# A graph attention layer: probabilities taken up one slot later, and the output normalised on GpSimd

## The diff under test

Everything behind the loads of `pt` comes one slot later on every engine (`s.before()`): splitting `pt`, context, projection, residual, statistics, normalisation. `pt` gets three buffers instead of two, `x_bf` five instead of four, the values six instead of five, and there is one slot more at the end. The output is normalised on GpSimd by one operation, (resid - mean) * rstd; the shift on GpSimd and the ScalarE pass with it are gone. The transposes of the probabilities and the issue of the `pt` loads stay in their slots.

```diff
...
 QUADS, SIDE = 4, 32
 LOAD = 4
 RING = 4
-V_RING = 5
+V_RING = 6
+PT_RING = 3
+BF_RING = 5
 NEG = -9000000000000000.0
 EPS = 1e-05
 FLOAT_MAX = 3.4028234663852886e38
-FIRST, LAST = -8, GRAPHS + 5
+FIRST, LAST = -8, GRAPHS + 6
 
 QK_CHUNKS = ((("q", 0), ("k", 0), ("q", 1)), (("k", 1), ("q", 2), ("k", 2)))
 
...
 
     def qk(self):
         return -2 <= self.n < GRAPHS - 2
+
+    def before(self):
+
+        return Slot(self.n - 1)
 
     def half(self, d):
         return (self.j + d) % 2
...
         x_in = sb("x_in", [TOK, RING, HID])
         x_quad = sb("x_quad", [128, 2, LOAD * QUADS, CH * SIDE])
         xt = sb("xt", [128, 2, CH * TOK])
-        x_bf = sb("x_bf", [TOK, RING, HID])
+        x_bf = sb("x_bf", [TOK, BF_RING, HID])
         adj_in = sb("adj_in", [TOK, RING, TOK], U8)
         edge_bias = sb("edge_bias", [TOK, 2, TOK])
 
...
 
         turned = sb("turned", [TOK, 2, QUADS, HEADS * SIDE])
 
-        pt = sb("pt", [TOK, 2, QUADS * HEADS * SIDE])
+        pt = sb("pt", [TOK, PT_RING, QUADS * HEADS * SIDE])
         pt_hi = sb("pt_hi", [TOK, 2, HEADS * TOK], F32R)
         pt_lo = sb("pt_lo", [TOK, 2, HEADS * TOK], F32R)
         ctx_hi = sb("ctx_hi", [128, CH, TOK], F32R)
...
                     if s.after(0):
                         sp.wait_ge(edges_done, s.at(1))
                     sp.dma_start(adj_in[:, s.j, :], adj[s.at(4)]).then_inc(adj_loaded[s.j], 16)
-                if s.has(-5):
-                    sp.wait_ge(normed_done, s.at(-4))
-                    sp.dma_start(out[s.at(-5)], normed[:, s.half(1), :]).then_inc(stored[s.half(1)], 16)
+                if s.has(-6):
+                    sp.wait_ge(normed_done, s.at(-5))
+                    sp.dma_start(out[s.at(-6)], normed[:, s.half(0), :]).then_inc(stored[s.half(0)], 16)
                 if s.has(-1):
-                    r = s.half(1)
+                    r, to, old = s.half(1), s.at(-1) % PT_RING, s.at(-3) % PT_RING
                     sp.wait_ge(turned_done, s.at(0))
                     if s.after(3):
-                        sp.wait_ge(pt_loaded[r], s.turn(-3, 2, 64))
+                        sp.wait_ge(pt_loaded[old], s.turn(-3, PT_RING, 64))
                     sp.dma_start(moved[r], turned[:, r]).then_inc(blocks_out[r], 16)
                     sp.wait_ge(blocks_out[r], s.turn(-1, 2))
-                    if s.after(3):
-                        sp.wait_ge(pt_lo_done, s.at(-2))
+                    if s.after(4):
+                        sp.wait_ge(pt_lo_done, s.at(-3))
                     for b in range(QUADS):
-                        sp.dma_start(pt[SIDE * b:SIDE * (b + 1), r, :].rearrange("i (a n) -> i a n", a=QUADS),
-                                     moved[r, :, b, :].rearrange("(a i) n -> i a n", i=SIDE)).then_inc(pt_loaded[r], 16)
+                        sp.dma_start(pt[SIDE * b:SIDE * (b + 1), to, :].rearrange("i (a n) -> i a n", a=QUADS),
+                                     moved[r, :, b, :].rearrange("(a i) n -> i a n", i=SIDE)).then_inc(pt_loaded[to], 16)
                 if s.after(-1) and (s.n + 9) // LOAD < GRAPHS // LOAD:
                     group, quad = divmod(s.n + 9, LOAD)
                     if quad == 0:
...
                 pool.wait_ge(x_loaded[s.j], s.turn(0, RING))
                 if s.n == 0:
                     pool.wait_ge(out_bias_made, 1)
-                if s.after(4):
-                    pool.wait_ge(resid_done, s.at(-3))
-                nc.gpsimd.tensor_tensor(x_bf[:, s.j, :], x_in[:, s.j, :], out_bias[:], ALU.add).then_inc(x_bf_done, 1)
+                if s.after(BF_RING):
+                    pool.wait_ge(resid_done, s.at(1 - BF_RING))
+                nc.gpsimd.tensor_tensor(x_bf[:, s.n % BF_RING, :], x_in[:, s.j, :], out_bias[:], ALU.add).then_inc(x_bf_done, 1)
 
             def pt_low(s):
-                r = s.half(0)
+                r, at = s.half(0), s.at(-2) % PT_RING
                 pool.wait_ge(pt_hi_done, s.at(-1))
                 nc.gpsimd.tensor_tensor(pt_lo[:, r, :].rearrange("k (h a j) -> k h a j", h=HEADS, a=QUADS),
-                                        pt[:, r, :].rearrange("k (a h j) -> k h a j", h=HEADS, a=QUADS),
+                                        pt[:, at, :].rearrange("k (a h j) -> k h a j", h=HEADS, a=QUADS),
                                         pt_hi[:, r, :].bitcast(F32).rearrange("k (h a j) -> k h a j", h=HEADS, a=QUADS),
                                         ALU.subtract).then_inc(pt_lo_done, 1)
 
...
                 nc.gpsimd.tensor_tensor(rstd[:, h:h + 1], var_eps[:, h:h + 1], minus_half[:],
                                         ALU.pow).then_inc(rstd_made, 1)
                 pool.wait_ge(rstd_made, s.at(-3))
-                nc.gpsimd.tensor_scalar(shift[:, h:h + 1], mean_var[:, h, 0:1], rstd[:, h:h + 1], -1.0,
-                                        ALU.mult, ALU.mult).then_inc(shift_made, 1)
+                if s.after(6):
+                    pool.wait_ge(stored[h], s.turn(-6, 2))
+                nc.gpsimd.tensor_scalar(normed[:, h, :], resid[:, h, :], mean_var[:, h, 0:1], rstd[:, h:h + 1],
+                                        ALU.subtract, ALU.mult).then_inc(normed_done, 1)
 
             def normalised(s):
                 pool.wait_ge(inv_done, s.at(1))
...
                     xt_low(s)
                 if s.has(0):
                     x_and_bias(s)
-                if s.has(-2):
-                    pt_low(s)
-                if s.has(-4):
-                    spread(s)
+                if s.before().has(-2):
+                    pt_low(s.before())
+                if s.before().has(-4):
+                    spread(s.before())
                 if s.has(0):
                     normalised(s)
 
...
                                xt[:, s.half(0), :].rearrange("p (c t) -> p c t", c=CH)).then_inc(xt_hi_done, 1)
 
             def pt_high(s):
-                r = s.half(0)
-                act.wait_ge(pt_loaded[r], s.turn(-2, 2, 64))
+                r, at = s.half(0), s.at(-2) % PT_RING
+                act.wait_ge(pt_loaded[at], s.turn(-2, PT_RING, 64))
                 nc.scalar.copy(pt_hi[:, r, :].rearrange("k (h a j) -> k h a j", h=HEADS, a=QUADS),
-                               pt[:, r, :].rearrange("k (a h j) -> k h a j", h=HEADS, a=QUADS)).then_inc(pt_hi_done, 1)
+                               pt[:, at, :].rearrange("k (a h j) -> k h a j", h=HEADS, a=QUADS)).then_inc(pt_hi_done, 1)
 
             def exps(s, p):
                 act.wait_ge(masked[p], s.at(1))
...
                 act.wait_ge(v_done, s.at(2))
                 nc.scalar.copy(v_hi[:, s.at(1) % V_RING, :], b_ps[:, 0:HID]).then_inc(v_hi_done, 1)
 
-            def norm(s):
-                h = s.half(0)
-                act.wait_ge(shift_made, s.at(-3))
-                if s.after(6):
-                    act.wait_ge(stored[h], s.turn(-6, 2))
-                nc.scalar.activation(normed[:, h, :], resid[:, h, :], ACT.Identity, scale=rstd[:, h:h + 1],
-                                     bias=shift[:, h:h + 1]).then_inc(normed_done, 1)
-
             def slot(s):
                 if s.has(4):
                     xt_high(s)
-                if s.has(-2):
-                    pt_high(s)
+                if s.before().has(-2):
+                    pt_high(s.before())
                 if s.has(0):
                     exps(s, 0)
                 if s.qk():
                     qk_high(s, 1)
                     qk_high(s, 0)
-                if s.has(-3):
-                    ctx_high(s)
+                if s.before().has(-3):
+                    ctx_high(s.before())
                 if s.qk():
                     qk_high(s, 2)
                 if s.has(0):
...
                     v_high(s)
                 if s.has(0):
                     exps(s, 2)
-                if s.has(-4):
-                    norm(s)
 
             weight_high("q")
             weight_high("k")
...
             def residual(s):
 
                 dve.wait_ge(proj_done, s.at(-3))
-                nc.vector.tensor_tensor(resid[:, s.half(0), :], o_ps[:, 0:HID], x_bf[:, s.j, :],
+                if s.after(6):
+                    dve.wait_ge(normed_done, s.at(-5))
+                nc.vector.tensor_tensor(resid[:, s.half(0), :], o_ps[:, 0:HID], x_bf[:, s.at(-4) % BF_RING, :],
                                         ALU.add).then_inc(resid_done, 1)
 
             def x_turned(s):
...
                 nc.vector.reciprocal(prob_inv[:, s.half(0), :], prob_sum[:, s.half(0), :]).then_inc(inv_done, 1)
 
             def slot(s):
-                if s.has(-4):
-                    residual(s)
+                if s.before().has(-4):
+                    residual(s.before())
                 if s.has(5):
                     x_turned(s)
                 if s.has(0):
...
                     masked_max(s, 1)
                 if s.has(-1):
                     probs_turned(s)
-                if s.has(-4):
-                    statistics(s)
+                if s.before().has(-4):
```

(22 more changed lines are left out.)

## The computation

```python
# x [128, 128, 384], adj [128, 128, 128] bool, six heads of 64
q, k, v = (heads(x @ W + b) for W, b in ((Wq, bq), (Wk, bk), (Wv, bv)))
scores = einsum('bhqd,bhkd->bhqk', q, k) / sqrt(64)
probs = softmax(scores + where(adj, 0, NEG)[:, None])
ctx = einsum('bhqk,bhkd->bhqd', probs, v)
y = x + concat_heads(ctx) @ Wf + bf
out = (y - mean(y)) / sqrt(var(y) + 1e-5)        # over the last axis
```

## Baseline

| | us |
|---|---|
| median of 3 runs | 1160.42 (1159.81 to 1161.15) |
| the profiled execution's own time | 1161.37 |
| its span | 1159.6 |

### One profiled run, no edit

One profiled execution on the slowest core, in us unless ns is written; L12 is line 12 of the kernel. 1 busy time (PEld: TensorE's weight loads), 2 busy tenths in 40 slices (PEclk: granted clock), 3 DMA queues, 4 the chain that ended last, 5 costly groups with the idle time before them and its releaser, 6 DMA issues.

```text
span 1159.6 us, 26059 instructions
## 1 busy us (share of the span) xinstructions
PE 1108.8 (96%) x8070; PEld 1092.5 (94%) x8070; DVE 996.7 (86%) x3283; ACT 979.0 (84%) x2885; POOL 848.2 (73%) x1029
## 2 busy tenths in 40 slices
PE   3899999999999999999999999999999999999985
PEld 3799999999999999999999999999999999999984
DVE  6698888898888898888898888898888889898883
ACT  4688888888788898889898888898888889888872
POOL 1477777877777777777877877777877877777773
PEclk9999999999999999999999999999999999999997
DMA  9245555555455555555555554455555555554442
GB/s 187 84 153 171 159 156 167 156 163 170 147 163 152 175 160 166 159 164 167 160 168 165 160 167 151 153 171 167 160 161 166 159 180 159 160 166 152 146 136 69
DMA packets 218267, 182.56 MB, mean 157 GB/s; under 512 B 101776, under 2 KB 201744, under 8 KB 218128
## 3 DMA queue, kind: packets, MB, share of 16 engines
q1 hardware_dynamic: 216784, 180.69, 51.5%
q10 hardware_dynamic: 1344, 0.20, 0.2%
HBM read 105.32 MB, written 75.50 MB: 156 GB/s over the span
## 4 chain that ended last, share of the span: by engine, by line
PE 54%; DVE 15%; DMA 15%; ACT 6%; SPq 5%; issue 4%; POOL 1%; POOLq 0%; DVEq 0%
DMA moved<-turned 7%; DMA x_quad<-in_x_dram 5%; PE b_ps L564 5%; PE b_ps L566 5%; PE b_ps L565 5%; PE o_ps L564 4%; SPq L225 4%; DVE turned L471 4%; PE o_ps L566 4%; PE o_ps L565 4%; ACT probs L340 3%; DVE neg_scores L460 3%; DVE k_lo L493 2%; PE c_ps L566 2%; PE a_ps L565 2%
## 5 line engine op out<-in xcount | busy, mean ns | idle before, releaser
L291 POOL TENSOR_TENSOR probs<-probs,prob_inv 128x768 f32<-128x768 f32 x128 | 188.4, 1472 | 210.5 <-DVE prob_inv L515 210.5
L340 ACT ACTIVATE probs<-neg_scores,neg_max 128x128 f32<-128x128 f32 x768 | 301.4, 394 | 46.4 <-DVE neg_max L460 43.5
L270 POOL TENSOR_TENSOR pt_lo<-pt,pt_hi 128x768 fp32r<-128x768 f32 x128 | 235.5, 1840 | 7.1 <-ACT pt_hi L333 7.1
L460 DVE CUSTOM_DVE_ANT_0 neg_scores<-sc_ps,edge_bias 128x128 f32<-128x128 f32 x768 | 178.6, 281 | 5.2 <-PE sc_ps L566 1.2
L503 DVE TENSOR_TENSOR ctx_lo<-pc_ps,ctx_hi 64x384 fp32r<-64x384 f32 x256 | 142.0, 555 | 16.4 <-ACT ctx_hi L369 10.3
L254 POOL TENSOR_TENSOR xt_lo<-xt,xt_hi 128x384 fp32r<-128x384 f32 x128 | 130.8, 1022 | 32.6 <-ACT xt_hi L327 22.8
L564 PE MATMUL o_ps<-wf_hi,ctx_hi 128*128 128x384 f32 x384 | 135.7, 353 | 17.4 <-DVE ctx_lo L503 16.8
L369 ACT CAST ctx_hi<-pc_ps 64x384 fp32r<-64x384 f32 x256 | 121.3, 474 | 28.2 <-PE pc_ps L566 23.3
L340 ACT ACTIVATION_READ_ACCUMULATOR probs<-neg_scores,neg_max 128x1 f32 x768 | 144.9, 189 | 0.0
L564 PE MATMUL b_ps<-wv_hi,xt_hi 128*128 128x384 f32 x384 | 131.5, 342 | 8.4 <-DVE k_lo L493 6.2
L265 POOL TENSOR_TENSOR x_bf<-x_in,out_bias 128x384 f32<-128x384 f32 x128 | 131.0, 1024 | 0.8 <-DVE out_bias L555 0.6
(11 more groups left out here) (98 smaller groups left out, 3957.4 us busy)
## 6 DMA issues: line engine op xcount, KB each, us to landing
moved<-turned SPq DMA_DIRECT2D x128, 384.0 KB, 2.3
pt<-moved SPq DMA_DIRECT2D x512, 96.0 KB, 2.2
x_quad<-in_x_dram SPq DMA_DIRECT2D x128, 192.0 KB, 3.1
x_in<-in_x_dram SPq DMA_DIRECT2D x128, 192.0 KB, 3.0
out_dram<-normed SPq DMA_DIRECT2D x128, 192.0 KB, 2.4
adj_in<-in_adj_dram SPq DMA_DIRECT2D x128, 16.0 KB, 2.6
stage_q<-in_L_gnn_Wq_dram SPq DMA_DIRECT2D x4, 144.0 KB, 3.5
stage_k<-in_L_gnn_Wk_dram SPq DMA_DIRECT2D x4, 144.0 KB, 5.2
```

Source lines behind the costliest of these rows:

```text
L270: nc.gpsimd.tensor_tensor(pt_lo[:, r, :].rearrange("k (h a j) -> k h a j", h=HEADS, a=QUADS), pt[:, r, :].rearrange("k (a h j) -> k h a j" ...
L291: nc.gpsimd.tensor_tensor(p, p, r, ALU.mult).then_inc(probs_done, 1)
L340: last = nc.scalar.activation(probs[:, s.half(0), cols], neg_scores[:, cols], ACT.Exp, scale=-1.0, bias=neg_max[:, s.half(0), h:h + 1], ac ...
L460: last = nc.vector.tensor_tensor_reduce(out=neg_scores[:, cols], in0=sc_ps[:, cols], in1=edge_bias[:, s.half(0), :], scale=-1.0, scalar=FL ...
```

## A guess before measuring

The prediction took TensorE to bound the steady part at 8.48 us a slot; 0 to 5 us won through ScalarE's shorter queue against a net 0 to 4 us for the drain gave about 1160 us, predicted 1159.5, range 1149 to 1167.

## On the chip

About level: a run takes 0.19% more time than it did.

The changed kernel takes 1163.38 us (median of 12 runs, 1160.47 to 1165.29) beside 1161.31 us for the kernel before (12 runs, 1159.81 to 1163.94): a ratio of 1.0019, 95% interval 1.0010 to 1.0028. It is slower by about 2 us, a little and clear of noise. The profiled execution took 1163.25 us, its span 1161.4 us.

A forecast was written before the change was run, and what follows sets the result against it.

The forecast's parts named there:

- no change: Whole kernel: sum about 1160 us, forecast 1159.5 us; chance 0.34 of staying within 0.2%.
- TensorE bounds the steady part: Steady slots on TensorE: score products that follow without a stall start 8.48 us apart; slots average about 8.7 us.
- the loss above that: Steady slots: roughly 0.2 us a slot, in one slot of each group of four, on the chain from the x_quad load.
- the 25 us: Steady slots: what they can give back in all, roughly 0.2 us a slot over 128 slots.
- ScalarE's relief: ScalarE's shorter queue may bring VectorE's operands a little earlier, worth 0 to 5 us in all.
- off the chain: ScalarE's wait for pt, 13.2 us in 600 us, 17 times, lies off the chain that starts at the x_quad load.
- GpSimd's new operation: On GpSimd: one added 128x384 operation, bounded by the subtraction of the same size, 1.018 us.
- GpSimd has time for it: GpSimd waits 1.6 us a slot for the reciprocal sums; about 0.6 us of it is left even with the new operation.
- The longer drain, less what comes back at the start: Behind the last scores: four contexts and projections instead of three, some regained at the start; net 0 to 4 us.
- its case for slower: Drain: the added context, split and projection delay the end about 5 us, start gives nothing back, 1165 us; slower by over 0.2%: 0.30.
- Expected back at the start: Start of the pipeline: some of the drain's cost comes back, since slot 3 has no context and projection there.

## Looking back

### Why the prediction, no change with 1159.5 us, was wrong

The main cause of the measured +2 us (1161.31 to 1163.38): the drain, the stretch from the last scores to the end, grew by 5.7 us (36.1 to 41.8), with five projections in a row instead of four and a slower normalisation at the end of each graph, and the start and the steady slots gave back less than that. In the two profiles the start gave back 1.2 us and the 112 slots in the middle 2.7 us, which leaves +1.9 us (spans of 1159.6 and 1161.4). With 16 graphs in place of 128, where few steady slots are left, the changed kernel took 199.33 us and the kernel before 192.18 us, 7.15 us more, and the drain grew by 5.4 us.

**TensorE bounds the steady part at 8.48 us a slot, and the loss above that sits in the slot that waits for the x_quad load (the input of the next four graphs), which the change leaves alone: right in the main.** That slot of four had a mean of 8.961 us before and 9.040 after. It held 13.5 us of the loss before; the other three slots of each group held 4.8 us. Together that is 18 us, less than the 25 us that the prediction had from a slot of 8.7 us; the measured mean is 8.643. With the load issued ahead of the other transfers the kernel before fell from 1168.25 to 1147.81 us and the changed kernel came to 1142.69 us, both on one chip.

**ScalarE's relief from the wait for pt (the transposed probabilities) and from the normalisation is worth 0 to 5 us: right, 2.7 us in the profiles.** The prediction called ScalarE's wait for pt off the chain. In most slots it is; in some the chain runs from a late pt through ScalarE's and VectorE's parts of the keys to TensorE, and one slot of 10.09 us came of it. The slots without an x_quad wait lost 4.8 us before and nothing after. The later slot did this, not the move of the normalisation: with the later slot alone these slots took 8.474 to 8.480 us, with the normalisation moved alone 8.50 to 8.65.

**GpSimd's new operation is bounded by the 1.018 us of a subtraction of the same size: wrong, it takes 1.663 us.** The claim that GpSimd has time for it in the steady part held all the same, barely: its list without a wait takes 8.43 us. With the x_quad load issued early every steady slot of the changed kernel was 8.48 us, with GpSimd busy for 90% of the span. Where it did cost is the drain, for which the prediction gave it no price: with the later slot alone the drain took 38.8 us, and with the operation as well 40.7 us on the same chip and 41.8 us on another.

**The longer drain, less what comes back at the start, is 0 to 4 us: wrong, and this is the step that failed. It is 4.5 us by the profiles and 7.15 us by the kernels with 16 graphs.** The drain alone grew by 5.4 to 5.7 us in three pairs of profiles. On one chip 3.7 us of this came with the later slot and 1.9 us with the GpSimd operation. The prediction put an added pass of about 5 us with nothing given back at the start only into its case for slower, 1165 us; that was nearer to what happened than its sum. Expected back at the start was what slot 2 or 3 saves without a context and a projection. The first such slot did shrink, from 8.87 to 6.34 us, but the next grew from 9.20 to 10.79 and the one behind it from 8.48 to 9.22. The waits of 40 to 75 us show where it went, before and then after:

```profile
DVE xt L450 <- DMA x_quad<-in_x_dram: 0.4, 1, 0.4
```

```profile
DVE xt L449 <- DMA x_quad<-in_x_dram: 3.5, 1, 3.5
```

VectorE came to the x_quad load earlier and waited longer, and TensorE behind it. With the x_quad load issued early in both kernels the same change won 4.0 us from scores 0 to 12.

The prediction's sum was about +2 for drain less start and -2.5 for ScalarE's relief; the profiles have +4.5 and -2.7. The time lies inside the range; the direction, no change, does not hold.

Open: the steady gain (2.7 us by the profiles, 5.1 us as the difference of 7.15 and 2.07 us), since the x_quad slots and the start scatter from run to run; and whether the change is slower on the chip where the kernel before took 1168.25 us. The changed kernel was not timed there, and the later slot alone was 2.6 us faster than the kernel before (0.4 to 3.6 us by its interval). So it is not shown whether the change would be a gain if the normalisation stayed on ScalarE, though that run and the drains point that way.

### What to carry to other kernels

A deeper software pipeline has a price that does not depend on the number of rounds: one more serial pass of the late stages in the drain. Here the drain grew by 3.7 us for the later slot alone and by 5.4 to 5.7 us with the slower normalisation, which the steady slots did not feel. Size a pass from the traces as its latency (here 5 to 7 us), not as its busy time, and do not count on the start to give it back while another wait is behind it. A kernel run with few rounds measures the price of start and drain together, several runs of it, since the start scatters. Moving a load early shows what a change would be worth without the wait that hides it.

### What the runs showed of the hardware

- On GpSimd the subtraction and multiplication of a 128x384 float32 tile by two per-partition scalars takes 1.663 us, longer than the two-input subtraction of the same size in the same profile (1.021 us). The Trainium skill's "GPSIMD Engine Reference", section 4.1 Engine selection, calls one-input elementwise work on GpSimd roughly line-rate and two-input work about half as fast as VectorE's. On the latter this trace agrees: VectorE's residual sum of the same size took 0.544 us (one input in PSUM). On the former it does not, if an operation with one tile and two per-partition scalars counts as one-input.
- A chain of waits that runs through an engine for 75% of the span did not mean that this engine set the pace: its list took 8.43 us, TensorE's 8.48, and issuing one load earlier brought all 112 steady slots to 8.48.
- In the drain TensorE's granted clock fell. The windows of 1152 to 1162 us (us; busy us of PE, PEld, DVE, ACT, POOL; granted clock, DMA share, GB/s), before and then after:

```profile
1152.00:1162.00 10.00, 1.77 (x9) 1.45 (x9) 1.30 (x3) 0.71 (x1) 1.05 (x3) 0.78 0.11 39
```

```profile
1152.00:1162.00 10.00, 2.92 (x9) 2.41 (x9) 1.30 (x3) 0.00 (x0) 3.04 (x4) 0.52 0.11 39
```

  The nine products of the last projection kept TensorE busy for 1.77 us before and 2.92 us after, the clock near its lower level of 1.2 GHz in the latter; before each projection of the drain TensorE had stood idle for 2.21 us or more. With 16 graphs it was the other way round (2.79 us before, 1.86 us after) and the drain still grew by 5.4 us, so the last projection's clock is not the cause of the growth.
- The granted clock sets what a pass of the drain costs. From one projection to the next, in the kernel before with the x_quad load early, at granted clocks of 0.50 and 1.00, and then in the changed kernel at 0.74:

```profile
1117.02:1124.39 7.37, 5.17 (x18) 4.87 (x18) 3.86 (x11) 3.82 (x9) 4.62 (x7) 0.50 0.41 135
...
1131.77:1136.84 5.07, 2.86 (x19) 2.67 (x19) 2.41 (x5) 2.12 (x4) 1.04 (x3) 1.00 0.11 39
```

```profile
1145.38:1152.04 6.66, 4.45 (x19) 4.24 (x19) 2.41 (x5) 0.94 (x2) 2.61 (x4) 0.74 0.08 30
```

  A pass took 5.07, 6.66 and 7.37 us, and the differences are those of TensorE's busy time (2.86, 4.45 and 5.17 us). The prediction's 5 us for an added pass is the price at the upper level, 2.4 GHz.
